# Third mask added by half queries in smaller tiles, no permuting product, another set-up order, and the scans' product k times v on GpSimd

## What was changed

The mask of the fourth block lies in four groups of 32 partitions instead of two of 64, with the queries split into two halves, and is added by matmuls of 32\*32 (maxima) and 32\*64 (exponentials) instead of 64\*128 and 64\*64. The columns of v are reordered in the weights, so the term with u is added on VectorE in `oturn` (which was a copy on ScalarE) and the product with `perm` is gone. The product of k and v moves from VectorE to GpSimd, issued one scan ahead. Of the set-up, the folding of weights and rows moves into the first tile's stages, and `rows` loads earlier. `ORDER` is a new string.

```diff
+ORDER = "AABAACBABCCBACACCBBABCBAACBAACABBCBBBBBCCBBCABCBBCBABBCAACBBBBCABBBBCBBACCABACCCBB"
 
...
-        m3 = sb("m3", [P, NB, S])
+        m3 = sb("m3", [P, NB, 2, S])
...
-                for d in range(2):
-                    sp.dma_start(m3[64 * d:64 * d + 64, :, :], amask_d[bass.ds(t * NB, NB), :, :].rearrange("b q k -> q b k")).then_inc(ld_3, 16)
+                for g in range(4):
+                    sp.dma_start(m3[32 * g:32 * g + 32, :, :, :], amask_d[bass.ds(t * NB, NB), :, :].rearrange("b (h x) k -> x b h k", h=2)).then_inc(ld_3, 16)
 
...
-                    src = vS[2 * jp + i::J, m, :].unsqueeze(1).broadcast_to([HT, J, NT])
+                    j = 2 * jp + i
+                    at = 32 * (j % 4) + HT * (j // 4)
+                    src = vS[at:at + HT, m, :].unsqueeze(1).broadcast_to([HT, J, NT])
                     sp.dma_start(vx[q % 3][:, i, :], src).then_inc(vx_ok[q % 3], 16)
 
...
                                         m0[group(r), b, :].unsqueeze(1).broadcast_to([32, 2, S]), False, i == 1)
                     else:
-                        for r in BY_HALF:
-                            last = into(ps[r][:, 256 * i:256 * i + 256].rearrange("p (v s) -> p v s", v=4), w("dup")[half(r), :],
-                                        m3[half(r), b, :].unsqueeze(1).broadcast_to([64, 4, S]), False, i == 1)
+                        for g in range(4):
+                            for r in range(4):
+                                last = into(ps[r][group(g), 256 * i:256 * i + 256].rearrange("p (v s) -> p v s", v=4), w("eye")[group(r), :],
+                                            m3[group(r), b, g % 2, :].unsqueeze(1).broadcast_to([32, 4, S]), False, i == 1)
                 last.then_inc(a_ps, 1)
 
...
                             else:
                                 into(out, kz3[group(r), b, 2 * j:2 * j + 2, :], q3T[group(r), b, :, :].rearrange("p k s -> p (k s)"), i + j == 0, False)
                 if layer == 1:
+
                     for i in range(2):
-                        for j in range(2):
-                            for r in BY_HALF:
-                                into(ps[r][j * S:(j + 1) * S, 256 * i:256 * i + 256].rearrange("p (v s) -> p v s", v=2),
-                                     m3[half(r), 2 * p + i, :], w("dup")[half(r), :].unsqueeze(1).broadcast_to([64, 2, P]), False, False)
+                        for q in range(2):
+                            for j in range(2):
+                                for r in range(4):
+                                    to = ps[r][j * S:(j + 1) * S, 256 * i:256 * i + 256].rearrange("p (v s) -> p v s", v=4)[:, :, 32 * q:32 * q + 32]
+                                    into(to, m3[group(r), 2 * p + i, q, :], w("eye")[group(r), :].unsqueeze(1).broadcast_to([32, 4, 32]), False, False)
                 for i in range(2):
                     b = 2 * p + i
...
                 for c in range(2):
                     for i in range(2):
-                        last = into(out[group(2 * c + i), 0:NT], w("sumh")[:, 32 * a:32 * a + 32], ab[2 * a + c][:, i, :, 0:S], a == 0, False)
-                if a == 1:
-                    last = into(out[:, 0:NT], w("perm"), cv[:, m, :], False, True)
+                        last = into(out[group(2 * c + i), 0:NT], w("sumh")[:, 32 * a:32 * a + 32], ab[2 * a + c][:, i, :, 0:S], a == 0, a == 1)
...
 
+            def fold_weights():
+
+                nat = ptC[:, 0:nn].rearrange("p (m k n) -> p m k n", m=4, k=2)
+                pe.wait_ge(ld_nat, 16)
+                pe.wait_ge(set_b, 1)
+                for m in range(2):
+                    for k in range(2):
+                        mm(kn(b4)[:, m, :], nat[:, 1, k, m * P:(m + 1) * P], nat[:, 0, k, :], start=(k == 0), stop=(k == 1))
+                    for k in range(2):
+                        last = mm(kn(b5)[:, m, :], nat[:, 2, k, m * P:(m + 1) * P], nat[:, 3, k, :], start=(k == 0), stop=(k == 1))
+                last.then_inc(set_pe, 1)
+
             def part_a(name, i, t):
                 if name in USES and (name, i, t) in SLOT:
                     k = SLOT[name, i, t]
                     if k >= FIRST_FREE:
                         pe.wait_ge(*spare(k))
+                if t == 0 and name == "turn0":
+                    fold_weights()
                 if name == "q0":
                     pe.wait_ge(ld_h[t % 3], t // 3 * 16 + 16)
...
                         do(name, i, t)
 
-            nat = ptC[:, 0:nn].rearrange("p (m k n) -> p m k n", m=4, k=2)
-            pe.wait_ge(ld_nat, 16)
-            for m in range(2):
-                for k in range(2):
-                    mm(kn(b4)[:, m, :], nat[:, 1, k, m * P:(m + 1) * P], nat[:, 0, k, :], start=(k == 0), stop=(k == 1))
-                for k in range(2):
-                    last = mm(kn(b5)[:, m, :], nat[:, 2, k, m * P:(m + 1) * P], nat[:, 3, k, :], start=(k == 0), stop=(k == 1))
-            last.then_inc(set_pe, 1)
             pe.wait_ge(ld_w, 16)
             for k in range(2):
-                mm(kn(ps[3])[:, 0, :], vec("vb0", k).broadcast_to([P, P]), w("o0", k), start=(k == 0), stop=(k == 1))
+                mm(kn(b4)[:, 0, :], vec("vb0", k).broadcast_to([P, P]), w("o0", k), start=(k == 0), stop=(k == 1))
             for k in range(2):
-                last = mm(kn(ps[3])[:, 1, :], vec("vb3").broadcast_to([P, P]), w("o3", k), start=(k == 0), stop=(k == 1))
+                last = mm(kn(b4)[:, 1, :], vec("vb3").broadcast_to([P, P]), w("o3", k), start=(k == 0), stop=(k == 1))
             last.then_inc(set_pe, 1)
-            pe.wait_ge(set_m, 1)
             pe.wait_ge(set_pool, 2)
             pe.wait_ge(set_dve, 5)
...
                         act.wait_ge(rd_ps, t * 4 + i // 2 - 1)
                     A(ab[i % 4][:, :, :, 0], s0[t % 3][:, m, :, 2 * jp:2 * jp + 2].rearrange("p b j -> p j b"), ACT.Copy).then_inc(a0_ok, 1)
-                elif name == "oturn":
-                    act.wait_ge(rd_ps, t * 4 + 2 * i + 2)
-                    A(oT[:, i, :], (b4, b5)[i][:, 0:NT], ACT.Copy).then_inc(ot_sb, 1)
                 elif name == "gnorm" and i == 0:
...
 
+            def outer(t, i):
+
+                pool.wait_ge(vx_ok[i % 3], (t * (3, 3, 2)[i % 3] + i // 3 + 1) * 32)
+                if i >= 4:
+                    pool.wait_ge(rd_ps, t * 4 + i // 2 - 1)
+                k = kS[:, i // 4, :].rearrange("p (b s) -> p b s", b=NB).unsqueeze(1).broadcast_to([P, 2, NB, S])
+                G.tensor_tensor(ab[i % 4][:, :, :, 1:S + 1], vx[i % 3].rearrange("p j (b s) -> p j b s", b=NB), k, ALU.mult).then_inc(a_ok, 1)
+
             def stage(name, i, t):
                 if name == "v0":
                     pool.wait_ge(set_b, 1)
@@ -1007,7 +1017,11 @@
                 elif name == "pr":
                     pool.wait_ge(pk_sb, t * 6 + 4)
                     G.tensor_tensor(ruk, rS[:, :, :], kS[:, :, :], ALU.mult).then_inc(ruk_ok, 1)
+                elif name == "ruk":
+                    outer(t, 0)
                 elif name == "scan":
+                    if i + 1 < 8:
+                        outer(t, i + 1)
                     pool.wait_ge(sc_ok, t * 8 + i + 1)
                     r = rS[:, i // 4, :].rearrange("p (b s) -> p b s", b=NB).unsqueeze(1).broadcast_to([P, 2, NB, S])
                     G.tensor_tensor(ab[i % 4][:, :, :, 0:S], st[i % 2][:, :, :, 0:S], r, ALU.mult).then_inc(pd_ok, 1)
...
                 elif name == "l2k":
-                    pool.wait_ge(ld_3, t * 32 + 32)
-                    G.tensor_scalar(m3[:, :, :], m3[:, :, :], LEAST, None, ALU.max).then_inc(m3_ok, 1)
+                    pool.wait_ge(ld_3, t * 64 + 64)
+                    G.tensor_scalar(m3[:, :, :, :], m3[:, :, :, :], LEAST, None, ALU.max).then_inc(m3_ok, 1)
...
 
+            def fold_rows():
+                dve.wait_ge(ld_rows, 16)
+                dve.wait_ge(set_pe, 1)
+                V.tensor_tensor(rows[:, ROWS.index("out_b"), :], rows[:, ROWS.index("out_b"), :], kn(b4)[:, 0, :], ALU.add)
+                V.tensor_tensor(rows[:, ROWS.index("bo"), :], rows[:, ROWS.index("bo"), :], kn(b4)[:, 1, :], ALU.add).then_inc(set_b, 1)
+
+            def fold_weights():
+                dve.wait_ge(ld_wb, 16)
+                for k in range(2):
+                    V.tensor_scalar(w("blk", k), w("blk", k), vec("u", k), None, ALU.mult)
+                dve.wait_ge(set_pe, 2)
+                V.tensor_scalar(flat(m_qk[:, :, :]), b4[:, :], 1.0 / 16.0, None, ALU.mult)
+                V.tensor_scalar(flat(m_vo[:, :, :]), b5[:, :], vec("alpha"), None, ALU.mult).then_inc(set_m, 1)
+
             def part_a(name, i, t):
+                if t == 0 and (name, i) == ("max0", 1):
+                    fold_rows()
+                if t == 0 and (name, i) == ("norm0", 0):
+                    fold_weights()
                 if name == "k0":
                     dve.wait_ge(ld_m, t * 32 + 32)
```

(51 more changed lines are left out.)

## The program it belongs to

```python
x = perceiver_attention_and_mlp(ctx_2048, x, mask_BxS2_ik0)       # 16 heads, softmax, MLP with GELU
x = rwkv_block(x, ctx_2048)                                       # see step()
x = small_cross_attention(x, ctx_2048)                            # one head, + alpha * delta
x = grouped_attention(x, ctx_2048, mask_Bx1xSxS2_ff0)             # 32 query heads, 8 key heads
# the recurrence of the second block, for every token:
def step(s, rkvw):
    r_t, k_t, v_t, w_t = rkvw
    a = k_t[..., :, None] * v_t[..., None, :]
    out = jnp.einsum('bhi,bhij->bhj', r_t, u * a + s)
    s = a + w_t[..., :, None] * s
    return (s, out)
# the mask of the fourth block:
scores = jnp.einsum('bkgld,bksd->bkgls', q, k) * scale
scores = scores + encoder_attention_mask[:, :, None, :, :]
attn = jax.nn.softmax(scores, axis=-1)
```

## Where the time went without the edit

| | |
|---|---|
| time, median of 3 runs | 1760.15 us (1754.41 to 1763.23) |
| the profiled execution: time, span | 1761.26 us, 1759.5 us |
| TensorE (PE) busy | 1585.7 us, 90% |
| PE busy between 270 and 1500 us | 1177.72 of 1230 us, granted clock 1.00 |
| PE busy between 0 and 80 us | 40.53 of 80 us |
| VectorE (DVE) busy | 1105.4 us, 63% |
| ScalarE (ACT) busy | 613.3 us, 35% |
| GpSimd (POOL) busy | 500.5 us, 28% |
| chain that ended last | PE 64%, DVE 21%, POOL 5%, issue 4%, ACT 3%, DMA 2% |

### One profiled run, no edit

How to read it: one execution, slowest core, us unless ns; L and a number is a source line. 1 busy time by engine, 2 the same in 40 slices (tenths; PEclk the granted TensorE clock), 3 DMA queues, 4 the chain that set the end, 5 groups by cost and what they waited for, 6 DMA issues and landing times.

```text
span 1759.5 us, 43483 instructions
## 1 busy us (share of the span) xinstructions
PE 1585.7 (90%) x18936; PEld 1180.5 (67%) x18936; DVE 1105.4 (63%) x1926; ACT 613.3 (35%) x1329; POOL 500.5 (28%) x492
## 2 busy tenths in 40 slices
PE   4687999999999999999999999999999999997765
PEld 3564777767777777777676776777777777765543
DVE  1246567665767776565766766576777656574732
ACT  1232343434234343433334343423434343331211
POOL 1023333323233332323233332323333232323310
PEclk8799999999999999999999999999999999998978
DMA  6002020201102020201102020100202020010100
GB/s 262 10 4 54 10 68 17 71 17 47 29 17 68 17 71 16 65 17 28 53 17 68 17 71 16 51 25 17 68 16 71 16 65 19 19 40 12 46 7 7
DMA packets 65533, 70.89 MB, mean 40 GB/s; under 512 B 19776, under 2 KB 54592, under 8 KB 64960
## 3 DMA queue, kind: packets, MB, share of 16 engines
q1 hardware_dynamic: 65344, 68.11, 13.3%
HBM read 30.33 MB, written 4.19 MB: 20 GB/s over the span
## 4 chain that ended last, share of the span: by engine, by line
PE 64%; DVE 21%; POOL 5%; issue 4%; ACT 3%; DMA 2%; SPq 0%; DVEq 0%; POOLq 0%; ACTq 0%
PE pw L396 27%; PE pw L377 8%; PE pw L371 8%; PE pw L583 6%; PE pw L577 5%; DVE mx L1054 5%; DVE ab L1180 2%; DVE tB L1093 2%; PE pw L689 2%; PE pw L382 2%; DVE ab L1176 1%; PE pw L504 1%; POOL ab L1013 1%; DVE ptC L1227 1%; DMA wb<-in_wb 1%
## 5 line engine op out<-in xcount | busy, mean ns | idle before, releaser
L1013 POOL TENSOR_TENSOR ab<-ab,kvrg 128x512 f32<-128x512 f32 x128 | 174.9, 1366 | 277.5 <-DVE ab L1180 277.5
L1180 DVE TENSOR_TENSOR_SCAN ab<-wS,ab 128x260 f32<-128x260 f32 x256 | 221.1, 904 | 5.9 <-ACT ab L908 1.5
L1054 DVE TENSOR_REDUCE mx<-pw 128x16 f32<-128x1024 f32 (+1 forms) x128 | 149.9, 1210 | 32.1 <-PE pw L396 31.8
L1006 POOL TENSOR_TENSOR big<-big,xaB 128x512 f32<-128x512 f32 x80 | 95.5, 1210 | 182.0 <-DVE big L1158 182.0
L371 PE MATMUL pw<-big,wb 128*128 128x256 f32 x512 | 127.8, 393 | 0.0
L577 PE MATMUL pw<-tA,wb 128*128 128x256 f32 x512 | 123.4, 391 | 0.7 <-DVE tA L1129 0.7
L583 PE MATMUL pw<-wb,ptA 128*128 128x256 f32 x512 | 118.6, 385 | 0.0
L862 ACT ACTIVATE ptA<-pw,wa 128x256 f32<-128x256 f32 x128 | 53.8, 471 | 165.6 <-PE pw L577 165.5
L371 PEld LDWEIGHTS pw<-big,wb 128*128 128x128 f32 x512 | 93.2, 192 | 23.2 <-issue 11.8
L577 PEld LDWEIGHTS pw<-tA,wb 128*128 128x128 f32 x512 | 95.9, 195 | 18.7 <-issue 5.5
L583 PEld LDWEIGHTS pw<-wb,ptA 128*128 128x128 f32 x512 | 94.8, 190 | 16.9 <-issue 5.2
(11 more groups left out here) (215 smaller groups left out, 3227.7 us busy)
## 6 DMA issues: line engine op xcount, KB each, us to landing
big<-kvrg SPq DMA_DIRECT2D x256, 128.0 KB, 2.4
hT<-in_h SPq DMA_DIRECT2D x16, 512.0 KB, 4.3
wb<-in_wb SPq DMA_DIRECT2D x1, 5120.0 KB, 23.6
a<-in_x SPq DMA_DIRECT2D x16, 256.0 KB, 3.1
xB<-in_x SPq DMA_DIRECT2D x16, 256.0 KB, 2.8
result<-c SPq DMA_DIRECT2D x16, 256.0 KB, 2.0
m<-in_mask SPq DMA_DIRECT2D x16, 128.0 KB, 2.5
m<-in_amask SPq DMA_DIRECT2D x32, 64.0 KB, 2.4
```

Source lines behind the costliest of these rows:

```text
L1006: G.tensor_tensor(v, v, xaB[:, :, :, 1:S + 1].rearrange("p k b s -> p (k b) s"), ALU.add).then_inc(xm_ok, 1)
L1013: G.tensor_tensor(ab[i % 4][:, :, :, 0:S], st[i % 2][:, :, :, 0:S], r, ALU.mult).then_inc(pd_ok, 1)
L1054: V.tensor_reduce(mx[:, 2 * j:2 * j + 2, g * p:g * p + g], pw[:, 2 * j:2 * j + 2, :].rearrange("p r (g s) -> p r g s", g=g), AXX, ALU.max) ...
L1180: last = V.tensor_tensor_scan(st[i % 2][:, j, :, :].rearrange("p b s -> p (b s)"), wS[:, i // 4, :, :].rearrange("p b s -> p (b s)"), ab[i ...
```

## Timing with the edit

The edit saved 3.3% of the run time.

The changed kernel takes 1701.8 us (median of 4 runs, 1696.48 to 1705.12) against 1758.5 us for the kernel before (4 runs, 1754.41 to 1763.23): a ratio of 0.9674, 95% interval 0.9638 to 0.971. It is 57 us faster.

A forecast was written before the change was run, and what follows sets the result against it. The prediction took TensorE to bound the kernel where it is full. From 1760 us it took 72 us for tiles and 15 us for the set-up, giving 1673 us, then added about 10 us of waits: 1683 us, range 1655 to 1718.

The forecast's parts named there:

- faster by over 0.5%: Whole kernel: the outcome expected against the kernel before, with a chance of 0.90; within 0.5% had 0.04, slower 0.06.
- the three gains that were counted: Whole kernel: mask products 3.4 us and permutation product 1.2 us a tile, plus 15 us once from the set-up.
- the mask: Mask products for maxima and exponentials on TensorE: smaller array tiles save about 0.85 us four times, 3.4 us a tile.
- the set-up: Starting chain: TensorE's first stage needs only the first loads, starts near 12 us instead of 32.34; 15 us gained.
- the permuting product: Product with the permutation on TensorE: removing its 0.6 us twice a tile saves 1.2 us a tile.
- That TensorE bounds the steady state: Between 270 and 1500 us: TensorE is busy 1177.72 of 1230 us, so removed products should shorten a tile's period.
- No gain and a little loss from GpSimd's products: k times v on GpSimd: 128 more products, some 175 us on top of 500.5 us, about 2.8 us a scan.
- relieves VectorE of 86.7 us: VectorE: moving the product k times v to GpSimd takes 86.7 us of work off it.
- the strongest way to end slower: GpSimd queue delays scans and norms: eight scans a tile 1.3 us longer each, 166 us in all, about 1840 us.
- the folding products: Set-up: products folding the weights, about 4 us, now standing inside the first attention.
- About 10 us of new waits: TensorE: some saved time turns into waits on VectorE, ScalarE and the longer GpSimd queue, about 10 us.
- The forecast sum of gains: Whole kernel: 4.6 us a tile over 16 tiles, about 72 us, plus 15 us of set-up, taken off 1760 us.

## Looking back

### Why the prediction was right, and where it was not

The forecast was 1683 us with a range of 1655 to 1718 us, and faster by over 0.5%; 1701.8 us were measured, 57 us faster than before. But the way there was partly wrong: of the three gains that were counted, the mask and the set-up came, and the permuting product was worth nothing. That the time still fell into the range is in part luck: the set-up gave 9 us more than forecast, which made up for part of what the mask and the permuting product fell short. Figures per tile below are a tenth of ten whole periods of the steady state.

**The main cause.** The 57 us come from the smaller matmuls of the mask and the new set-up. A kernel with these two alone, and all else as before, took 1698.4 us (ratio 0.9658, interval 0.9642 to 0.9674), the same as the whole change within the intervals. Dropping the permuting product, moving k times v to GpSimd and the new order together added nothing: step by step they took that kernel from 1698.4 to 1783.7 us (the product dropped, its addition on VectorE), then to 1709.0 us (the new order) and to 1701.8 us (k times v on GpSimd). What mask and set-up bring each without the other in the kernel before was not run.

**That TensorE bounds the steady state** was right: the mask and set-up alone cut TensorE's work by 2.84 us a tile (96.24 to 93.40) and the tile by 2.63 us (100.53 to 97.90).

**The mask, forecast at 3.4 us a tile (54 us),** was mis-sized. I took the shape of 32\*64 with 128 columns, 1.13 us from start to start for 64 records, for both of its uses, and set it against whole durations of 2.00 and 2.01 us, where from start to start the old products took 1.93 and 1.94 us. The exponentials took 0.93 us and saved 1.01 us. The maxima, in 32\*32 with 256 columns, took 1.42 us and saved only 0.51 us of 1.93 us. Twice each makes 3.0 us a tile; TensorE's busy time showed 2.84 us. With the mask alone put back, the changed kernel took 1734.4 us, 33 us more (2.00 us a tile); in the kernel with mask and set-up alone the tile was 2.63 us shorter than before, 42 us over 16 tiles.

**The permuting product, forecast at 1.2 us a tile (19 us),** is the step that failed. TensorE's work did fall by 0.93 us a tile between the kernel with mask and set-up alone and the whole change. But its idle time rose by 1.33 us, so that the tile is 0.41 us longer. What I left out is that the product went together with an engine change of the step that takes the scans' sums out of PSUM: a copy on ScalarE became an addition on VectorE, which takes its work in order behind the scans and the maxima. With the old order of stages and k times v on VectorE, dropping the product in this way cost 85 us (1698.4 to 1783.7 us): TensorE waited 5.53 us a tile for the step, 0.47 us with the copy on ScalarE. The new order removes that wait (0.55 us a tile), but in it TensorE's sums over the state wait longer for GpSimd: 1.18 us a tile with k times v on VectorE and 1.79 us with it on GpSimd, against 0.30 us before.

**No gain and a little loss from GpSimd's products** was nearly right: with k times v back on VectorE the changed kernel took 1709.0 us, 7 us more, so the move was a small gain there; in the old order it was a loss of 13 us (1783.7 to 1796.7 us). The forecast that it relieves VectorE of 86.7 us was wrong: the scans beside it took 1135 ns in the mean against 854 ns without it, and VectorE's busy time fell by only 25.8 us. What was named as the strongest way to end slower, each scan 1.3 us longer on the path to TensorE for 10 us a tile and 1840 us, did not happen.

**The set-up, forecast at 15 us,** gave 24 us: with it alone put back the changed kernel took 1725.6 us. I took 12 us as the start and subtracted about 4 us for the folding products. TensorE started at 11.30 us, 21.0 us earlier, and from there to the MLP the changed kernel needed 42.4 us where the old one needed 46.8 us, though the folding is inside. Part of that is the clock: the first projection took 1.89 us at a granted clock of 1.00 (11 to 14 us), and 3.78 us at 0.50 in the kernel before (32.0 to 36.2 us), where TensorE had been idle for 8.30 us ahead of it.

**About 10 us of new waits** was too little: 1.55 us a tile of new idle time, 25 us over 16 tiles. The forecast sum of gains was 87 us (16 times 4.6 us is 73.6 us and not 72, which changes little). It compares with 24 us of set-up and 60 us of TensorE work (3.77 us a tile), 84 us, of which the new waits took 25 us; 59 us are left, and 57 us were measured. So the size of the gross gain was met, partly by terms that offset each other, and the waits were not.

### What to carry to other kernels

Where one engine is full, count a removed product only together with what takes over its job: here the addition went to an in-order engine, TensorE waited for it, and the wait was 5.53 us a tile in one order of stages and 0.55 us in another. Parts of a change that are fitted to each other (here the engine of a step and the order of stages) can't be valued by undoing them singly: undoing the dropped product cost 51 us and undoing the order 95 us, and yet the two together with the move of k times v to GpSimd were worth nothing. A wait for a load at the start was worth its whole length here: the start came 21.0 us earlier and 24 us were gained, and what moved out of it added nothing that the time shows.

### What the runs showed of the hardware

- **Smaller array tiles gain less than their number.** The maxima's mask went from 16 records of 64\*128 to 64 of 32\*32, both with 256 columns, and from 1.93 to 1.42 us. If all disjoint parts of the array ran side by side, 8 rounds of two records would become 4 rounds of sixteen, and 0.97 us would be left (an estimate from the 1.93 us). Nor does the count of records alone set the 1.42 us: 64 records of 32\*64 with 128 columns took 0.93 us. The Trainium skill ("TensorEngine Tiling (Array Packing)", Tiling Modes) counts 16 tiles in the 32×32 mode, and in its Overview (Theoretical Speedup) it gives up to 16 times as the theoretical maximum over the whole array; the trace shows a factor of 1.36 for this step from 64\*128.
- **Scans and GpSimd's multiplications disturb each other.** A scan on VectorE took 665 ns at best. In the changed kernel its median was 1091 ns; with only k times v put back on VectorE it was 688 ns, as in the kernel before (687 ns). GpSimd's product of the state with r took 1.18 us while VectorE reduced the maxima out of PSUM (947.86 us, kernel before) and 1.54 us beside VectorE's product and scans (945.09 us). The Trainium skill says the two engines share their interfaces to SBUF, with contention for instructions of two SBUF inputs ("GPSIMD Engine Reference", Specifications); scans and products both have two, the reduction out of PSUM has none, and the trace agrees.
- **The broadcast copies of v got slower with another source layout.** Their median from issue to landing was 2.4 us before, where a copy reads every eighth partition, and 3.8 us in the changed kernel, where it reads 16 adjacent ones, for the same 128 KB. With the columns of v and the permuting product put back as before it was 2.4 us again, and the share of the DMA engines' time that the queue took fell from 20.9% to 14.6%. In the changed kernel it cost little: GpSimd waited 5.8 us for these copies in all. The Trainium skill says that bandwidth depends on how many of the 16 DMA ports of SBUF the partitions reach ("SBUF — State Buffer", Door 1: the DMA port swizzle); by its formula 16 adjacent partitions reach 4 and every eighth of 128 reach 8, and the trace agrees in direction, though the time grew by 1.6 times and not by 2.
- **The clock followed a pause.** With the order of stages and k times v put back as before, TensorE idled 4.69 us at one place of the steady state; the granted clock was 0.72 in the 6 us around that pause and 0.71 in the next 6 us, a mean between the levels of 2.4 and 1.2 GHz, with TensorE busy throughout the latter. The records behind the pause took longer: 0.69 us for two transposes that take 0.44 us elsewhere.
